# Four joints of a transformer kernel reordered: keys' bias, Sinkhorn's front, the front and end of the second attention, and the first row turns of the experts

**Profiler page.** One profiled execution on the slowest core, in us unless ns is written; L12 is line 12 of the kernel. 1 busy time (PEld: TensorE's weight loads), 2 busy tenths in 40 slices (PEclk: granted clock), 3 DMA queues, 4 the chain that ended last, 5 costly groups with the idle time before them and its releaser, 6 DMA issues.

```text
span 618.5 us, 13060 instructions
## 1 busy us (share of the span) xinstructions
PE 530.9 (86%) x3993; PEld 364.3 (59%) x3993; DVE 424.7 (69%) x1166; ACT 317.2 (51%) x751; POOL 130.1 (21%) x163
## 2 busy tenths in 40 slices
PE   6798777878999999999999299999998369999980
PEld 5677534454666666666666257777775246666650
DVE  3788556651776788788788268999982547754454
ACT  1465455455887554564554035666565038863220
POOL 5110000007500000000366312111110066003440
PEclk9966556577999999999999558999998569999995
DMA  8753426346744344344454882232311326411116
GB/s 227 210 187 136 154 78 181 109 137 187 182 154 141 116 140 162 110 139 161 144 188 147 150 175 75 66 75 76 110 33 31 118 80 200 157 52 44 61 63 192
DMA packets 33965, 79.59 MB, mean 129 GB/s; under 512 B 4856, under 2 KB 21696, under 8 KB 33904
## 3 DMA queue, kind: packets, MB, share of 16 engines
q1 hardware_dynamic: 29872, 67.77, 36.5%
q0 software_dynamic: 4032, 11.02, 6.1%
HBM read 62.53 MB, written 16.24 MB: 127 GB/s over the span
## 4 chain that ended last, share of the span: by engine, by line
PE 70%; DVE 14%; issue 4%; DMA 4%; ACT 4%; POOL 1%; SPq 1%; POOLq 0%; DVEq 0%; ACTq 0%
PE bank L805 26%; PE bank L828 12%; PE bank L816 4%; PE bank L954 3%; DVE region L1583 3%; PE bank L928 3%; PE bank L939 2%; DMA region<-normal_rows,gi 2%; PE bank L777 2%; PE bank L699 2%; PE bank L908 2%; PE bank L880 1%; PE bank L888 1%; DMA whi<-token_results 1%; PE bank L623 1%
## 5 line engine op out<-in xcount | busy, mean ns | idle before, releaser
L805 PE MATMUL bank<-whi,region 128*128 x504 | 172.1, 384 | 0.0
L1266 DVE SCALAR_TENSOR_TENSOR wlo<-stage,whi 128x768 f16<-128x768 f32 x96 | 91.4, 959 | 16.7 <-ACT whi L1002 16.7
L1129 ACT ACTIVATE sg<-bank 128x256 f32<-128x256 f32 x126 | 48.4, 384 | 103.4 <-PE bank L805 102.9
L805 PE MATMUL bank<-wlo,region 128*128 x252 | 96.8, 384 | 0.0
L1479 DVE SCALAR_TENSOR_TENSOR hh<-bank,sg 128x256 f32<-128x256 f32 x126 | 53.3, 423 | 58.9 <-ACT sg L1129 52.1
L553 POOL DMA_INDIRECT token_results<-region,si x42 | 48.3, 1150 | 208.6 <-DVE region L1493 207.3
L1002 ACT ACTIVATE whi<-stage 128x768 f16<-128x768 f32 x96 | 80.5, 847 | 0.0
L805 PEld LDWEIGHTS bank<-whi,region 128*128 128x128 f16 x504 | 49.8, 99 | 47.9 <-issue 2.4
L828 PE MATMUL bank<-whi,hThi 128*128 x252 | 68.8, 273 | 1.2 <-DVE hTlo L1485 1.0
L1583 DVE TENSOR_REDUCE region<-bank 112x1 f32<-112x375 f32 x128 | 64.4, 537 | 6.3 <-PE bank L928 5.8
L828 PE MATMUL bank<-wlo,hThi 128*128 x252 | 68.7, 273 | 0.0
(11 more groups left out here) (240 smaller groups left out, 855.9 us busy)
## 6 DMA issues: line engine op xcount, KB each, us to landing
stage<-in_wst SPq DMA_DIRECT2D x48, 768.0 KB, 4.1
whi<-token_results SPq DMA_DIRECT2D x16, 224.0 KB, 5.5
keys<-region SPq DMA_DIRECT2D x16, 187.5 KB
values<-region SPq DMA_DIRECT2D x8, 375.0 KB
wlo<-keys SPq DMA_DIRECT2D x16, 187.5 KB, 3.8
whi<-values SPq DMA_DIRECT2D x8, 375.0 KB
normal_rows<-xn SPq DMA_DIRECT2D x2, 896.0 KB, 6.5
normal_rows<-xn SPq DMA_DIRECT2D x8, 224.0 KB, 3.3
```

What stands on the lines that cost most here:

```text
L805: last = pe.matmul(pb[par][:, :], st[:, s, k, :], mvg[:, w, ds(off + k * 2 * FC, 2 * FC)], start=(n == 0), stop=(n == 3 * KD - 1))
L1129: nc.scalar.activation(sg[:, par, :], pb[par][:, 0:FC], ACT.Silu, scale=1.0 / WSCALE).then_inc(S("silu_ready"), 1)
L1266: nc.vector.scalar_tensor_tensor(wlo[:, w, at], stage[:, v, half * (EW // 2):(half + 1) * (EW // 2)], WSCALE, whi[:, w, at], ALU.mult, ALU ...
```

**Starting point.**

| what | measured |
|---|---|
| TensorE, VectorE, ScalarE busy | 530.9 us (86%), 424.7 us (69%), 317.2 us (51%) |
| share of the chain that ended last | TensorE 70%, VectorE 14%, issue 4%, DMA 4%, ScalarE 4% |
| keys' bias, the last transfer ahead of the fold | issued from 2.21, landing takes 2.69 to 5.17 |
| TensorE idle before the last tile's second turn, first attention | 66.7 to 69.8, 2.57 us of it put down to the norm on VectorE |
| last piece's copies on ScalarE | end at 146.30 |
| first product of the experts (six matmuls) | 2.56 us from 148.42, later ones 1.29 us |
| last head products, turn of the values, end of attention 2 | end 474.23; turn 0.95 us from 475.91 |
| granted TensorE clock, tenths of full, 40 slices | 9966556577999999999999558999998569999995 |

**Computes.**

```python
def sinkhorn(cost, n_iters=20, epsilon=0.05):
    la = cost / epsilon
    for _ in range(n_iters):
        la = la - logsumexp(la, axis=-1, keepdims=True)
        la = la - logsumexp(la, axis=-2, keepdims=True)
    return exp(la)

# layer 0: x = x + attention(layernorm(x), ctx); 1 head
q, k, v = query @ Wq + bq, key @ Wk + bk, value @ Wv + bv
out = softmax(q @ k.T) @ v
# layer 0 experts: x = x + ffn(layernorm(x))
pi = sinkhorn(-(xf @ gate_W.T))
_, top_idx = top_k(pi, 2)
y = einsum('enf,edf->end', silu(g) * u, W_down)      # g, u = xf @ W_gate, xf @ W_up
out = sum(y[top_idx[:, k], n] * pi[:, k:k + 1] for k in range(2))
# layer 1: the same with 16 heads, scores scaled by 1/4, an output projection Wo + bo,
# and softmax(x @ router_w.T) as routing, 8 experts of inner width 512
```

**Change tried.** It does six things. (1) The keys' bias becomes one more column of the transposed key weights, so that the fold makes its products with the same matmuls, and its own transfer and four narrow products go. (2) The product of the value bias with the output weights moves into the loop of the first attention, and its addition to the start of routing. (3) In Sinkhorn's front the first column step is a reciprocal that scales the first turn, in place of a logarithm, a subtraction and an exponential. One piece of the three made ahead moves behind the columns' maximum. (4) The last two pieces come after the turns of the first two tiles' rows. (5) The units ahead of the second attention's loop are spread over more heads. (6) In the trip after the last sequence a table of its own places the units.

```diff
@@ -84,13 +84,16 @@
 UNITS = {0: (("xnT2", -2),), 2: (("shift1", 0),), 3: (("logits", -2),), 6: (("avT", -1), ("xnT1", 2)), 8: (("cat", -1),),
          10: (("wo", -1), ("q", 2)), 12: (("shift0", 1), ("place0", 2)), 14: (("place1", 2),)}
 
-BEFORE = {-1: (("xnT1", 0), ("q", 0), ("place0", 0), ("place1", 0)), 7: (("xnT1", 1), ("shift0", 0), ("q", 1)),
-          11: (("place0", 1), ("place1", 1))}
+BEFORE = {-1: (("xnT1", 0), ("q", 0), ("place0", 0)), 1: (("xnT1", 1),), 5: (("place1", 0),), 7: (("q", 1),),
+          11: (("shift0", 0),), 13: (("place0", 1), ("place1", 1))}
+
+LAST_UNITS = {2: (("avT", -1),), 4: (("xnT2", -2),), 6: (("cat", -1),), 8: (("logits", -2),), 10: (("wo", -1),)}
+
 
 
 def units_here(b, h):
 
-    for name, step in UNITS.get(h, ()):
+    for name, step in (LAST_UNITS if b == B else UNITS).get(h, ()):
         if 0 <= b + step < B and (name, b + step) not in sum(BEFORE.values(), ()):
             yield name, b + step
...
@@ -571,22 +573,18 @@
 
         @block.tensor
         def _(pe):
-            pe.wait_ge(S("fold_in"), 16 * 4)
+            pe.wait_ge(S("fold_in"), 16 * 3)
 
             f = pb[7]
             for k in range(KD):
                 for e in range(KD):
-                    pe.matmul(f[:, k * C:(k + 1) * C], wq0T[:, e, k * 128:(k + 1) * 128], wk0T[:, e, :],
+                    pe.matmul(f[:, k * (C + 1):(k + 1) * (C + 1)], wq0T[:, e, k * 128:(k + 1) * 128], wk0T[:, e, :],
                               start=(e == 0), stop=(e == KD - 1))
             for e in range(KD):
-                pe.matmul(f[:, 2 * C:2 * C + 1], wk0T[:, e, :], bq0[:, e:e + 1], start=(e == 0), stop=(e == 1))
-            for k in range(KD):
-                for e in range(KD):
-                    pe.matmul(f[:, 2 * C + 1 + k:2 * C + 2 + k], wq0T[:, e, k * 128:(k + 1) * 128],
-                              bk0[:, e:e + 1], start=(e == 0), stop=(e == 1))
+                pe.matmul(f[:, 2 * C + 2:2 * C + 3], wk0T[:, e, 0:C], bq0[:, e:e + 1], start=(e == 0), stop=(e == 1))
             for e in range(KD):
                 last = pe.matmul(f[:, 2 * C + 3:2 * C + 4], bq0[:, e:e + 1].to_broadcast([128, 128]),
-                                 bk0[:, e:e + 1], start=(e == 0), stop=(e == 1))
+                                 wk0T[:, e, C:C + 1], start=(e == 0), stop=(e == 1))
             last.then_inc(S("fold_ps"), 1)
 
...
@@ -678,6 +676,15 @@
                     out0(t - 1)
                 if 0 <= t - 2:
                     route(t - 2)
+                if t == B:
+
+                    pe.wait_ge(S("attn1_in"), 16 * 9)
+                    pe.wait_ge(S("la_ready"), B - NB + 1)
+                    for m in range(KD):
+                        last = pe.matmul(pb[0][0:T, 0:D], bv1[:, m:m + 1].to_broadcast([128, T]), wo1[:, m, :],
+                                         start=(m == 0), stop=(m == KD - 1))
+                    last.then_inc(S("bv_ps"), 1)
+            pe.wait_ge(S("la_ready"), B)
             pe.wait_ge(S("const"), 7)
             pe.wait_ge(S("pool_step"), 4)
...
@@ -709,13 +716,14 @@
             def routing(lay):
                 if lay == 0:
 
-                    for n in range(AHEAD):
+                    for n in range(AHEAD - 1):
                         piece(n)
                     pe.wait_ge(S("cmax_part"), 1)
                     pe.transpose(pb[0][0:E, 0:T], cc[:], ident[0:T, 0:T]).then_inc(S("cmaxT"), 1)
                     pe.wait_ge(S("cdiag_ready"), 1)
                     pe.matmul(pb[1][0:T, 0:E], ones[0:E, 0:T], cdiag[:], start=True, stop=True
                               ).then_inc(S("cmax_all"), 1)
+                    piece(AHEAD - 1)
 
                     def colsum(n):
...
@@ -758,7 +766,7 @@
                                          start=(k == 0 and b == 0), stop=(k == TOPK - 1 and b == B - 1))
                 last.then_inc(S("inverse_ps"), 1)
                 if lay == 0:
-                    for n in range(BEFORE_INVERSE, 4 * B):
+                    for n in range(BEFORE_INVERSE, 4 * B - 2):
                         piece(n)
                 for s in range(READ_FIRST[lay], READ_FIRST[lay] + READ_THEN[lay]):
...
@@ -771,6 +779,8 @@
                         pe.reg_load(expert_at[at], te[0:1, at:at + 1])
                     g0 = lay * TILES + s
                     pe.wait_ge(S(f"rows{s}"), 16 * (lay + 1))
+                    if lay == 0 and s in (2, 3):
+                        pe.wait_ge(S("vs_sb"), 2 * B - 3 + s)
                     if s >= 2:
                         pe.wait_ge(S("xT_sb"), g0 - 1)
                     for k in range(KD):
@@ -779,10 +789,13 @@
                     last.then_inc(S("rows_turned"), 1)
 
                 if lay == 0:
-                    pe.wait_ge(S("vs_sb"), 2 * B)
-                    pe.wait_ge(S("kl_sb"), 2 * B)
+                    pe.wait_ge(S("vs_sb"), 2 * B - 2)
                 turn_x(0)
                 turn_x(1)
+                if lay == 0:
+                    for s in range(2):
+                        pe.wait_ge(S("xT_sb"), s + 1)
+                        piece(4 * B - 2 + s)
 
                 for p in range(PHASES[lay]):
...
@@ -818,6 +831,8 @@
                         last.then_inc(S("hT_ps"), 1)
 
                     def down(s, par):
+                        if lay == 0 and p == 0 and s == 0:
+                            pe.wait_ge(S("kl_sb"), 2 * B)
                         off = pe.snap(expert_at[s], min_val=0, max_val=(E - 1) * EW)
                         pe.wait_ge(S("hT_lo"), s + (G + 1))
...
@@ -833,12 +848,6 @@
 
                     pipeline(gate_up, turn_x if p == 0 else lambda s: None, turn_h, down)
 
-            pe.wait_ge(S("attn1_in"), 16 * 9)
-            pe.wait_ge(S("la_ready"), B)
-            for m in range(KD):
-                last = pe.matmul(pb[3][0:T, 0:D], bv1[:, m:m + 1].to_broadcast([128, T]), wo1[:, m, :],
-                                 start=(m == 0), stop=(m == KD - 1))
-            last.then_inc(S("bv_ps"), 1)
             routing(0)
             experts(0)
...
@@ -1081,10 +1090,6 @@
                 nc.scalar.activation(rl[:], rr[:], ACT.Ln).then_inc(S("act_out"), 1)
                 act.wait_ge(n, 3)
                 nc.scalar.activation(pv, lv, ACT.Exp).then_inc(S("act_out"), 1)
-                act.wait_ge(n, 4)
-                nc.scalar.activation(cc[:], pb[0][0:T, 0:E], ACT.Ln).then_inc(S("act_out"), 1)
-                act.wait_ge(n, 5)
-                nc.scalar.activation(pv, lv, ACT.Exp).then_inc(S("act_out"), 1)
                 for k in range(AHEAD):
...
@@ -1116,6 +1122,9 @@
 
                 x_high(0)
                 x_high(1)
+                if lay == 0:
+                    piece(4 * B - 2)
+                    piece(4 * B - 1)
                 for p in range(PHASES[lay]):
                     ph = sum(PHASES[:lay]) + p
...
@@ -1318,6 +1326,8 @@
 
                     ch(nc.vector.tensor_reduce(rr[:], la[:], AX.X, ALU.max))
                     nc.vector.tensor_tensor(la[:], la[:], over_e(rr), ALU.subtract).then_inc(a_in, 1)
+                    dve.wait_ge(S("bv_ps"), 1)
+                    ch(nc.vector.tensor_tensor(bo1[:], pb[0][0:T, 0:D], bo1[:], ALU.add))
                     dve.wait_ge(a_out, 1)
                     nc.vector.tensor_reduce(rr[:], pi[:], AX.X, ALU.add).then_inc(a_in, 1)
...
@@ -1335,13 +1345,7 @@
                     nc.vector.tensor_reduce(cl[:], pi[:].rearrange("p b e -> p e b"), AX.X, ALU.add
                                             ).then_inc(S("colpart"), 1)
                     dve.wait_ge(S("colsum"), 1)
-
-                    nc.vector.tensor_copy(cl[:], pb[0][0:T, 0:E]).then_inc(a_in, 1)
-                    dve.wait_ge(a_out, 4)
-                    nc.vector.tensor_tensor(la[:], la[:], over_b(cc[:]), ALU.subtract).then_inc(a_in, 1)
-                    dve.wait_ge(a_out, 5)
-
-
+                    ch(nc.vector.reciprocal(cc[:], pb[0][0:T, 0:E]))
 
                     def sink_turn(n, scaled, c_in, r_out, meanwhile=None):
...
@@ -1356,14 +1360,13 @@
 
                     def take_in(j):
 
-                        dve.wait_ge(a_out, j * 3 + 7)
+                        dve.wait_ge(a_out, j * 3 + 5)
                         ch(nc.vector.tensor_tensor(la[:], la[:], over_e(log_r), ALU.add))
                         nc.vector.tensor_tensor(la[:], la[:], over_b(log_c[:]), ALU.add).then_inc(a_in, 1)
 
...
@@ -1642,10 +1643,10 @@
         "ctxT": ctx.transpose(2, 0, 1),
         "ctxN": ctx.reshape(B, NKC, KC, C).transpose(2, 0, 1, 3),
         "wq0T": chunks(f["L0_xattn_Wq"].T, KD),
-        "wk0T": chunks(f["L0_xattn_Wk"].T, KD),
+        "wk0T": np.concatenate([chunks(f["L0_xattn_Wk"].T, KD), f["L0_xattn_bk"].reshape(KD, 128).T[:, :, None]],
+                               axis=2),
         "wv0": f["L0_xattn_Wv"],
         "bq0": f["L0_xattn_bq"].reshape(KD, 128).T,
-        "bk0": f["L0_xattn_bk"].reshape(KD, 128).T,
         "bv0": np.broadcast_to(f["L0_xattn_bv"], (T, D)),
         "wq1": chunks(f["L1_xattn_Wq"], KD),
```

(36 more changed lines are left out.)

**Estimate beforehand.** Every joint changed was taken to lie on the chain of waits, so gains add: 1.9 + 2.4 + 2.7 - 2.0 + 2.5 + 1.0 = 8.5 us off 619.9 gives 611.4 us, range 608.4 to 615.8.

**Effect.** Run time went down by 0.65%.

Over twelve runs each the changed kernel takes 615.31 us (612.63 to 618.36) and the kernel before 619.40 us (617.33 to 622.84): ratio 0.9935, 95% interval 0.9912 to 0.9958, about 4.1 us faster. Beside the experiments, on another occasion, four runs of the changed kernel had a median of 614.44 us against 620.40: ratio 0.9889, interval 0.9833 to 0.9945. The intervals overlap; the gain is 4 to 7 us. Ratios of one kernel from two occasions differ by 0.5%, so the terms of a microsecond or two are read from the stages of the traces. The forecast was 8.5 us.

A forecast was written before the change was run, and what follows sets the result against it.

The forecast's parts named there:

- Sinkhorn's front: Logarithm and exponential with table loads, 79.70 to 82.74 us, replaced by one reciprocal: 2.7 of 3.0 us off.
- The start: Before the first tile's turn: four narrow key bias products (1.71 us) and one awaited transfer go: 1.9 us off.
- Value bias product moved into the first attention: Between last logits and Sinkhorn: the 2.03 us product moves into a TensorE gap, its addition beside ScalarE: 2.4 us off.
- The join to the experts: Between second tile's row turn and first expert product: two pieces now stand there, about 1.1 plus 0.9: 2.0 us lost.
- The front of attention 2: Before the first maximum: eight of sixteen placing products leave; spreading units recovers perhaps 1.7 us of VectorE waits: 2.5 us off.
- The end of attention 2: Last head products' turn no longer stands behind the previous tile's router work: 1.0 us off.
- The way to the other side: Experts: longer TensorE wait leaves the low clock; ten more tiles cost 13 us, ending near 624; slower by over 0.5%: 0.02.

**Why the prediction was right in direction and twice too large.**

The forecast was 611.4 us with a range of 608.4 to 615.8, from a sum of 8.5 us. The kernel got faster and its 615.31 us lie within the range, near its upper edge; the measured gain, 4.1 us of 619.40 (and 6.0 of 620.40 in a second comparison), is half of the sum to seven tenths of it.

**The main cause of the gain is the entry of routing and Sinkhorn.** The value bias product of 2.03 us and its addition left the way from the last logits to the first column part, 7.70 us before and 5.25 in the mean of six profiles; and in Sinkhorn's first column step a reciprocal took the place of a logarithm and an exponential, which brought the token list 1.5 us closer. That is 3.9 us of the 5.0 that the traces add up to. The start adds 1.3 us, the end of attention 2 1.05 and its front 0.6, and the join to the experts gives 1.9 back. These sizes are read from the stages of the traces; no run took the two main parts back alone.

**Value bias product moved into the first attention: right.** Forecast 2.4 us, measured 2.45. The first attention, which took it in, became 1.8 us shorter all the same, from the fold of the weights to the last logits.

**The join to the experts: the loss right, its terms not, and the one part that should be undone.** The forecast was a loss of 2.0 us, because the last two pieces of keys and values were put behind the turn of the second tile's rows; the rows were waited for and the pieces were not. With the two pieces put back in front, the changed kernel took 611.42 us against 621.13 (ratio 0.9849, the lowest measured; the changed kernel with the part in had 0.9935 and 0.9889 in its two comparisons), and its stretch from the token list to the second phase was 62.75 us instead of 64.5. The same part alone on the kernel before made it slower, 622.15 against 620.40 us (ratio 1.0036, interval 1.0009 to 1.0063). The 2.0 us came out with some luck. I had counted 1.1 us for the value products, half of a row of six; but those six were the very two pieces, two records for each product, and they took 2.65 us, so that 3.28 us lay between turn and first expert product. Against that the rows were turned 0.5 to 0.8 us sooner after the list. And the way of the loss had a piece that the forecast lacked: ScalarE copies the last keys until 146.65 us and only then loads the activation's table, so that its first activation, at 147.97, and not the expert product, sets the rest.

**Sinkhorn's front: the mechanism right, the term mis-sized.** I counted the full stretch from the table load to the end of the exponential, 3.04 us, as removable, less 0.3 for pieces of keys and values. But the column sum itself runs in it, under the table load: it was ready at 80.62 and the scaled turn began at 82.91, so only 2.3 us were ScalarE's alone, and a reciprocal (0.24 us) was added. The sum then waited 0.55 us behind a piece that had been moved behind the columns' maximum; with that piece later, column part to reciprocal fell from 1.45 to 0.90 us. 2.3 - 0.24 - 0.55 = 1.5 us, as measured, against 2.7 forecast. Each table load took 1.28 us in the trace. The Trainium skill, "ScalarE: Activation LUTs", What ACT_TABLE_LOAD costs, gives about 1283 ns for the load, and the trace agrees.

**The front of attention 2: the largest miss, 2.5 us forecast and 0.6 in the mean of the traces.** The change spread the small jobs ahead of the loop over more heads. With their old order put back the kernel had ratio 0.9899, beside 0.9889 and 0.9935 with the new one: the times show no difference. Two steps failed. First, taking eight of sixteen placing products out of the way was to give 0.8 us. But ScalarE's copy of the first half, 0.54 us, had run under the second half's products and now stood open, so that the way from the first results to the first scores shortened by 0.13 us only (9.88 to 9.75). Second, I read VectorE's 3.8 us of waiting for scores as gaps that a better order closes. After the change it still waited 3.8 us. TensorE ran at 1.2 GHz there; in the 6.00 us that begin 10 us after the first results it had been busy for 5.34 us, and now it was for 5.96. So 0.62 us of gap was all that the new order could fill there, and the rest of the waiting was TensorE at work. The mean of 0.6 us hides two cases: the stage took 42.2 and 42.5 us in two profiles in which the high clock came for good 27.3 and 27.2 us after the first results, and 43.8 to 44.1 in three in which it did so only after 31.1 to 31.8. In these three, and in one of the two, it had come once before and gone again: in one of the three the mean was 0.59, 0.70 and 0.74 of full speed in three successive stretches of 6 us from 361 us on. With two levels only, a clock that had risen once for good would show 1.00 after the first of these. In the first profile of the changed kernel it was 0.50, 0.56 and 1.00. The Trainium skill, "TensorE: Matmul & The Clock Gate", The HAM clock gate, says that the point at which the clock rises differs between runs of one kernel; the two profiles of the changed kernel agree with that, 1.00 against 0.74 in the same part of the work.

**The start: 1.9 us forecast, 1.3 measured.** The narrow products did go, and from the fold's first product to the last logits it became 1.8 us shorter in the mean. But the fold began at 5.46 to 6.04 us instead of 5.21 to 5.39: with one small transfer fewer, the one that is now last took 3.2 to 3.8 us to land, where the one dropped had taken 2.48 and 2.67. I had counted an earlier start. Before, the same transfer that is now last had landed in 2.5 us. Whether the key weights' wider rows or the next transfer close behind do this was not tried.

**The end of attention 2: 1.0 us forecast, 1.05 measured.** The step held: the turn behind the last head products began 0.75 us after them in the second profile of the changed kernel, and 1.53 us before. The first profile showed 2.4 us, of which 0.9 was the last output product at the high clock (1.10 us); four further profiles of the same order had about 2.0 us for it, as before.

**The way to the other side**, a low clock that holds on in the experts and costs 13 us, did not come: from the second phase of the experts to their first results it was 145.4 to 145.9 us everywhere. The first product ran at the low clock where the pieces stood in front again, and that cost one wait of 0.83 us on ScalarE.

**What to carry to other kernels.**

Before a stretch of the chain is booked as removed, look for what ran underneath it: a column sum under a table load, a ScalarE copy under TensorE products. It becomes the new wait, and the gain is only the difference. Before a time is halved for half of the work, see how many records one product has. Idle time of a waiting engine is room only if the engine it waits for has gaps; read the busy share and the granted clock of that engine in the same stretch first. When work is moved out of the way into a place between a late arrival and its user, count what each engine must still serve there, not only the one that is being fed. And read a stage from several profiles before pricing it: here one stage differed by 1.9 us between profiles of the same code.

**What the runs showed of the hardware that was not expected.**

- The granted TensorE clock of the same code in the same part of the second attention was 1.00 in one profile and 0.74 in another, and the stage was 1.2 us longer in the second. The last output product took 1.10 us in one profile and about 2.0 in four others.
- The last transfer before the fold, 1 KB, took 3.20 to 3.79 us to land in six profiles with wider key weights ahead of it, and a transfer of the same size took 2.48 and 2.67 us as the last one before.
- The second tile's rows were turned 8.6 to 9.7 us after the token list in seven profiles, and 5.1 us after it in the one with no store issued in the 7.6 us around the first two gathers.
- The same first attention, in six profiles of the changed kernel and its variants, ended between 69.56 and 72.03 us, a spread larger than what its change gained (1.3 us).
